# Attention and feed-forward layer on eight cores: order of the rotary angles, rotations in place in PSUM, and when the first scores start

**Profile.** How to read it: one execution, slowest core, us unless ns; L and a number is a source line. 1 busy time by engine, 2 the same in 40 slices (tenths; PEclk the granted TensorE clock), 3 DMA queues, 4 the chain that set the end, 5 groups by cost and what they waited for, 6 DMA issues and landing times.

```text
span 123.6 us, 2236 instructions; the slowest of 8 cores (121.9 to 123.6 us)
## 1 busy us (share of the span) xinstructions
PE 116.8 (95%) x752; PEld 99.7 (81%) x752; DVE 103.5 (84%) x237; ACT 64.9 (52%) x192; POOL 65.3 (53%) x71
## 2 busy tenths in 40 slices
PE   6899959997999999999999999999999999999990
PEld 6884428885688888889988999999999999988860
DVE  1799559899989676999898879999999999999032
ACT  4010359998587696878833547444444144451000
POOL 3304672888999926996791443333333846531000
PEclk9999999999999999999999999999999999999999
DMA  4899778459999299999960000455455400000004
GB/s 87 190 292 315 221 158 211 152 114 216 337 298 324 74 286 234 347 311 318 323 266 3 0 0 5 162 176 163 142 172 180 174 27 0 0 0 5 0 0 170
DMA packets 6295, 19.94 MB, mean 161 GB/s; under 512 B 747, under 2 KB 1515, under 8 KB 5867
## 3 DMA queue, kind: packets, MB, share of 16 engines
q1 hardware_dynamic: 4972, 15.79, 41.2%
q0 software_dynamic: 1024, 3.80, 11.5%
q10 hardware_dynamic: 288, 0.22, 0.6%
HBM read 19.28 MB, written 0.52 MB: 160 GB/s over the span
## 4 chain that ended last, share of the span: by engine, by line
PE 73%; DMA 10%; POOL 5%; DVE 3%; SPq 2%; ACT 2%; issue 1%; DVEq 0%; POOLq 0%
PE bank L994 48%; DMA wkv_raw<-wkv 10%; PE bank L1139 8%; PE bank L1121 5%; PE bank L1109 5%; PE bank L1011 3%; POOL rstd L367 2%; PE bank L1205 2%; POOL km L374 1%; SPq L293 1%; POOL rope_S L401 1%; DVE xgTL L738 1%; PE bank L1062 1%; ACT xgTH L505 1%; ACT sq L498 1%
## 5 line engine op out<-in xcount | busy, mean ns | idle before, releaser
L452 POOL TENSOR_TENSOR low<-full,high 128x512 fp32r<-128x512 f32 x16 | 21.3, 1335 | 27.6 <-ACT high L583 27.6
L583 ACT ACTIVATE high<-full 128x512 fp32r<-128x512 f32 x32 | 19.5, 631 | 22.4 <-DVE full L927 22.4
L932 DVE TENSOR_TENSOR low<-full,high 128x512 fp32r<-128x512 f32 x16 | 23.9, 1494 | 0.0
L994 PE MATMUL bank<-x1H,high 128*128 128x256 f32 x64 | 18.4, 287 | 0.0
L994 PE MATMUL bank<-x1H,low 128*128 128x256 f32 x64 | 18.0, 281 | 0.0
L994 PE MATMUL bank<-x1L,high 128*128 128x256 f32 x64 | 17.9, 280 | 0.0
L927 DVE SCALAR_TENSOR_TENSOR full<-int,s_up 128x512 f32<-128x512 int32 x16 | 15.8, 986 | 0.0
L994 PEld LDWEIGHTS bank<-x1H,high 128*128 128x128 f32 x64 | 12.1, 189 | 1.0 <-POOL low L452 0.5
L994 PE MATMUL bank<-high,x2H 128*128 128x512 f32 x32 | 12.6, 395 | 0.0
L994 PE MATMUL bank<-high,x2L 128*128 128x512 f32 x32 | 12.6, 394 | 0.0
L994 PE MATMUL bank<-low,x2H 128*128 128x512 f32 x32 | 12.6, 393 | 0.0
(11 more groups left out here) (175 smaller groups left out, 278.5 us busy)
## 6 DMA issues: line engine op xcount, KB each, us to landing
int<-w_steps SPq DMA_DIRECT2D x16, 512.0 KB, 10.6
wkv_raw<-wkv SPq DMA_DIRECT2D x2, 512.0 KB, 11.4
s_up<-s_up_in SPq DMA_DIRECT2D x1, 1024.0 KB, 9.6
upB<-up_b POOLq DMA_DIRECT2D x1, 1024.0 KB, 7.8
wo_raw<-wo SPq DMA_DIRECT2D x1, 1024.0 KB, 8.4
dnA<-dn_a POOLq DMA_DIRECT2D x1, 768.0 KB, 10.3
xT_raw<-xT SPq DMA_DIRECT2D x2, 256.0 KB, 5.1
wq_raw<-wq SPq DMA_DIRECT2D x2, 256.0 KB, 7.1
```

Of the source, the lines that this page charges most:

```text
L452: nc.gpsimd.tensor_tensor(low_w, full_w, high_w.bitcast(F32), ALU.subtract).then_inc(low_up, 1)
L583: nc.scalar.activation(half_of(slots[j % SLOTS][HIGH], half), half_of(slots[j % SLOTS][FULL], half), ACT.Copy).then_inc(high, 1)
L932: nc.vector.tensor_tensor(low_w, full_w, high_w.bitcast(F32), ALU.subtract).then_inc(low_dn, 1)
L994: mm = nc.tensor.matmul(dst, w, m, start=(first and i == 0), stop=(last and i == len(pairs) - 1))
```

**Timings so far.**

| what | us |
|---|---|
| time, median of 3 runs | 126.37 |
| the three runs | 125.49, 126.37, 139.31 |
| profiled execution, its own time | 125.43 |
| span of its slowest core | 123.6 (cores 121.9 to 123.6) |
| TensorE matmuls busy, share of the span | 116.8, 95% |
| VectorE busy | 103.5, 84% |
| ScalarE busy | 64.9, 52% |
| GpSimd busy | 65.3, 53% |
| granted TensorE clock, by core | 0.997 to 1.0 |

**Task.**

```python
def cond(x, Wq, Wk, Wv, Wo, q_norm_scale, k_norm_scale, k_blocks, v_blocks, block_tables, kv_lens):
    q, k, v = [heads of x @ W.T for W in (Wq, Wk, Wv)]
    q = _rope(_rms(q, q_norm_scale), pos)      # pos = kv_lens + arange(T)
    k = _rope(_rms(k, k_norm_scale), pos)
    # new keys and values go to pages block_tables[pos // 16]; several sequences may share pages
    k_blocks = k_blocks.at[blk, :, off, :].set(k)
    v_blocks = v_blocks.at[blk, :, off, :].set(v)
    k_all, v_all = k_blocks[block_tables], v_blocks[block_tables]
    scores = q @ k_all.T * 256 ** -0.5         # masked: pos - 256 < key position <= pos
    return softmax(scores) @ v_all @ Wo.T
# _rms: x * rsqrt(mean(x * x) + 1e-6) * (1 + scale)
# _rope: [x1 * cos - x2 * sin, x2 * cos + x1 * sin], angle = pos / 10000 ** (i / 32)
# ffn: 4-bit weights with scales for blocks of 64, biases, low-rank additions, ReLU between
out = x + ffn(cond(x, ...))
```

**Change tried.** On VectorE the angle arithmetic up to the rounded turns goes ahead of the first tokens' low part, and the low part of tokens 1 goes from amid the three subtractions of 2 pi behind them. The low parts of tokens 2 and 3 move behind the first key cosines and ahead of the query rotation. Products with cosine are written over their inputs in PSUM, and the halves of a key rotation too; the tiles `km1` and `krot` go. The sine products of query tile 0 and of key tile 2 move from VectorE to GpSimd. The query table carries the negative scale and the mask the other sign, so that the step which turned the norm factors goes. On ScalarE the first queries are copied ahead of tokens 0, their sums run in one piece, the second queries are copied ahead of rows 0, and the table load for Exp comes behind the first key sums. On TensorE the third tile's projection runs through between the transposes of keys 0 and 1, two dummy repetitions ahead of the first scores go, and these scores wait for the low parts only ahead of the products that read them.

```diff
@@ -146,7 +146,6 @@
         sm = [sa(f"sm{i}", [P, KQ * P]) for i in range(SM)]
         pt = [sa(f"pt{i}", [P, KQ * P]) for i in range(SM)]
         least, den, rden = [sa(n, [P, HEADS]) for n in ("least", "den", "rden")]
-        turned = sa("turned", [P, TT, H])
         rstd = sa("rstd", [P, KT + TT, H])
@@ -166,9 +165,10 @@
         xgT = [[sp_(f"xgT{p}{i}", [P, KD, P], F32R) for i in range(2)] for p in "HL"]
         old = sp_("old", [P, TT, ROW])
         sq = sp_("sq", [P, D])
-        qrow, qm1, qm2 = [[sp_(f"{n}{t}", [P, D]) for t in range(TT)] for n in ("qrow", "qm1", "qm2")]
+        qrow, qm2 = [[sp_(f"{n}{t}", [P, D]) for t in range(TT)] for n in ("qrow", "qm2")]
+        qm1 = sp_("qm1", [P, D])
         sqk = [sp_(f"sqk{i}", [P, NKV]) for i in range(2)]
-        km1, km2, krot = [[sp_(f"{n}{i}", [P, NKV]) for i in range(c)] for n, c in (("km1", 2), ("km2", 2), ("krot", KQ))]
+        km2 = [sp_(f"km2{i}", [P, NKV]) for i in range(2)]
         NA = TT + KT
         ang, turns, dist = [sp_(n, [P, NA, HALF]) for n in ("ang", "turns", "dist")]
         trig = sp_("trig", [P, 2, NA, HALF])
...
@@ -358,7 +358,7 @@
             def mask_of(t):
                 pool.wait_ge(before_ready, 1)
                 at = KQ * P + t * P
-                nc.gpsimd.tensor_tensor(mask[t][:], steep[:, 0:KQ * P], steep[:, at:at + KQ * P], ALU.subtract).then_inc(mask_ready, 1)
+                nc.gpsimd.tensor_tensor(mask[t][:], steep[:, at:at + KQ * P], steep[:, 0:KQ * P], ALU.subtract).then_inc(mask_ready, 1)
             def factor(row, n, step, done):
@@ -386,7 +386,7 @@
                     pool.wait_ge(cos_ready, 2)
                 else:
                     pool.wait_ge(sin_ready, 2)
-                nc.gpsimd.tensor_tensor(by_head(dst[t][:]), by_head(qrow[t][:]), rope[kind][:, t:t + 1, :].to_broadcast([P, H, HD]),
+                nc.gpsimd.tensor_tensor(by_head(dst[:]), by_head(qrow[t][:]), rope[kind][:, t:t + 1, :].to_broadcast([P, H, HD]),
                                         ALU.mult).then_inc(done, 1)
             def query_factor(t, step):
@@ -404,18 +404,20 @@
             key_sines(0)
             sines(0)
             key_factor(0, 2)
+            query_product(qm2[0], "S", 0, qm2_ready)
             key_sines(1)
             key_factor(1, 3)
+            key_sines(2)
             key_factor(2, 4)
             mask_of(0)
             query_product(qm1, "C", 1, qm1_pool)
-            query_product(qm2, "S", 1, qm2_ready)
+            query_product(qm2[1], "S", 1, qm2_pool)
             key_sines(KT - 1)
             key_factor(3, 5)
             pool.wait_ge(qm1_pool, 1)
-            pool.wait_ge(qm2_ready, TT)
-            a, b, o = [v.rearrange("p (h e d) -> p h e d", h=H, e=2) for v in (qm1[1][:], qm2[1][:], qrot[:])]
+            pool.wait_ge(qm2_pool, 1)
+            a, b, o = [v.rearrange("p (h e d) -> p h e d", h=H, e=2) for v in (qm1[:], qm2[1][:], qrot[:])]
             nc.gpsimd.tensor_tensor(o[:, :, 0, :], a[:, :, 0, :], b[:, :, 1, :], ALU.subtract).then_inc(qr_pool, 1)
             nc.gpsimd.tensor_tensor(o[:, :, 1, :], a[:, :, 1, :], b[:, :, 0, :], ALU.add).then_inc(qr_pool, 1)
             mask_of(1)
@@ -527,23 +529,24 @@
                 act.wait_ge(kv_neg_ready, 1)
                 nc.scalar.activation(steep[:, KQ * P:], steep[:, KQ * P:], ACT.Relu, bias=kv_neg[:]).then_inc(before_ready, 1)
+            queries_out(0)
             token_high(0)
             kv_weights_high(KD - 1)
-            queries_out(0)
-            query_sums(0, range(H // 2))
+            query_sums(0, range(H))
             token_high(1)
-            query_sums(0, range(H // 2, H))
+            queries_out(1)
             raw_rows(0)
-            token_high(2)
             act.wait_ge(angles, 1)
             nc.scalar.activation(trig[:, 0], dist[:], ACT.Sin, bias=half_pi[:], scale=-1.0).then_inc(trig_ready, 1)
             nc.scalar.activation(trig[:, 1], ang[:], ACT.Sin).then_inc(trig_ready, 1)
+            token_high(2)
+            key_sums(0)
             nc.scalar.activation(warm[:, 1:2], half_pi[:], ACT.Exp)
-            key_sums(0)
             raw_rows(1)
             token_high(3)
             key_sums(1)
+            positions_before()
             def key_high(t):
                 act.wait_ge(kT_ready, t + 1)
@@ -552,9 +555,7 @@
             raw_rows(2)
             key_sums(2)
-            positions_before()
             query_high(0)
-            queries_out(1)
             for t in range(KQ):
                 key_high(t)
             raw_rows(3)
@@ -752,29 +753,28 @@
             weights_low(1)
             until(batch)
             batch = then(nc.vector.tensor_tensor(gsel[:], gsel[:], iin[:, C_KVA:C_KVA + B].unsqueeze(1).to_broadcast([P, KT, B]), ALU.mult))
-            nc.vector.tensor_scalar(sc_qk[:, 0, :], cst[:, C_QS:C_QS + HD], 1.0, SCALE, ALU.add, ALU.mult).then_inc(qk_scales, 1)
+            nc.vector.tensor_scalar(sc_qk[:, 0, :], cst[:, C_QS:C_QS + HD], 1.0, -SCALE, ALU.add, ALU.mult).then_inc(qk_scales, 1)
             until(batch)
             batch = then(nc.vector.tensor_reduce(kvg[:], gsel[:], AX.X, ALU.add))
             nc.vector.tensor_scalar(sc_qk[:, 1, :], cst[:, C_KS:C_KS + HD], 1.0, None, ALU.add).then_inc(qk_scales, 1)
             until(batch)
             position = then(nc.vector.tensor_tensor(pos_f[:, TT:NA], kvg[:], gt_i[:], ALU.add))
-            token_low(0)
             until(position)
             angle = then(nc.vector.tensor_tensor(ang[:], pos_f[:].unsqueeze(2).to_broadcast([P, NA, HALF]),
                                                  cst[:, C_INV:C_INV + HALF].unsqueeze(1).to_broadcast([P, NA, HALF]), ALU.mult))
-            weights_low(2)
             until(angle)
             angle = then(nc.vector.tensor_scalar(turns[:], ang[:], 1.0 / TWO_PI, RND, ALU.mult, ALU.add))
+            until(angle)
+            angle = then(nc.vector.tensor_scalar(turns[:], turns[:], RND, None, ALU.subtract))
+            token_low(0)
+            weights_low(2)
             weights_low(3)
             until(angle)
-            angle = then(nc.vector.tensor_scalar(turns[:], turns[:], RND, None, ALU.subtract))
-            until(angle)
-            for i, part in enumerate(two_pi_parts()):
+            for part in two_pi_parts():
                 angle = then(nc.vector.scalar_tensor_tensor(out=ang[:], in0=turns[:], scalar=-part, in1=ang[:], op0=ALU.mult, op1=ALU.add))
-                if i == 1:
-                    token_low(1)
                 until(angle)
+            token_low(1)
             after(nc.vector.tensor_scalar(ang[:], ang[:], 3.1415925, -3.1415925, ALU.min, ALU.max))
             nc.vector.scalar_tensor_tensor(out=dist[:], in0=ang[:], scalar=-1.0, in1=ang[:], op0=ALU.mult, op1=ALU.max).then_inc(angles, 1)
@@ -789,50 +789,38 @@
                 nc.vector.tensor_tensor(o[:, :, 0, :], a[:, :, 0, :], b[:, :, 1, :], ALU.subtract).then_inc(done, 1)
                 nc.vector.tensor_tensor(o[:, :, 1, :], a[:, :, 1, :], b[:, :, 0, :], ALU.add).then_inc(done, 1)
-            def query_product(dst, kind, ready, done):
+            def query_cosines():
                 dve.wait_ge(q_out, 1)
-                dve.wait_ge(ready, 2)
-                nc.vector.tensor_tensor(dst[0][:].rearrange("p (h d) -> p h d", h=H), q_bank[0][:].rearrange("p (h d) -> p h d", h=H),
-                                        rope[kind][:, 0:1, :].to_broadcast([P, H, HD]), ALU.mult).then_inc(done, 1)
+                dve.wait_ge(cos_ready, 2)
+                heads = q_bank[0][:].rearrange("p (h d) -> p h d", h=H)
+                nc.vector.tensor_tensor(heads, heads, rope["C"][:, 0:1, :].to_broadcast([P, H, HD]), ALU.mult).then_inc(qm1_ready, 1)
             def rotate_queries():
                 dve.wait_ge(qm1_ready, 1)
                 dve.wait_ge(qm2_ready, 1)
                 dve.wait_ge(q_sums, H)
-                rotate(qrow[0][:], qm1[0][:], qm2[0][:], H, qr_ready)
+                rotate(qrow[0][:], q_bank[0][:], qm2[0][:], H, qr_ready)
             def keep_old_rows(t, cols, done):
                 nc.vector.copy_predicated(kvrow[:, t, cols], keep_old[:, t:t + 1].to_broadcast([P, NKV]), old[:, t, cols]).then_inc(done, 1)
             def key_cosines(t):
-                heads = lambda v: v.rearrange("p (g d) -> p g d", g=G)
                 dve.wait_ge(row_out, t + 1)
-                if t >= 2:
-                    dve.wait_ge(kr_ready, 2 * (t - 1))
                 dve.wait_ge(cos_ready, 1)
-                nc.vector.tensor_tensor(heads(km1[t % 2][:]), heads(kv_bank[t][:, 0:NKV]), rope["C"][:, TT + t:TT + t + 1, :].to_broadcast([P, G, HD]),
-                                        ALU.mult).then_inc(km1_ready, 1)
-
-
-            def key_sines(t):
-                heads = lambda v: v.rearrange("p (g d) -> p g d", g=G)
-                dve.wait_ge(kr_ready, 2 * (t - 1))
-                dve.wait_ge(km2_ready, t)
```

(60 more changed lines are left out.)

**Outcome.** The kernel now needs 0.82% more time.

The changed kernel takes 127.52 us (median of 18 runs, 126.05 to 128.94), the kernel before 125.81 us. The ratio is 1.0082 with a 95% interval of 1.0052 to 1.0112: slower, by about 1.0 us. The medians lie further apart than the ratio, because the ratio leaves out runs over 1.5% above the fastest.

What follows compares the result with a forecast made beforehand. It took a relay of rotated queries and keys between GpSimd, VectorE, ScalarE and TensorE to end last ahead of attention; -0.8 +0.4 +0.3, near -0.1 us, from about 125.9 gave 125.8 us, range 124.6 to 127.1.

Steps and rivals of the forecast that it cites:

- the two dropped dummy repetitions: On TensorE before the first scores: 0.55 us lost to dummies, to be won back by dropping them.
- ScalarE's copy of the queries: On ScalarE, queries copied ahead of tokens 0: predicted to cost 0.2 us.
- the rotated queries: Ahead of the query transposes: predicted near 29.3 us instead of 28.87, as GpSimd takes over a sine product.
- next to no net gain there: Up to the first pair's scores: predicted to end at 34.9 us against 35.0, near -0.1 us in all.
- GpSimd's extra product: First query sine product taken over by GpSimd: predicted 1.27 us, standing in front of key tile 1.
- -0.8 +0.4 +0.3: Predicted sum for the end of the first pair's scores: 0.8 us won, 0.4 and 0.3 us lost, near -0.1 us.
- costs of 0.2 and 0.5 us: 0.2 us for copying queries ahead of tokens 0; 0.5 us for the last keys' high part, no longer covered.
- GpSimd's chain: If it slips further, it delays keys 2, the mask and keys 3; with 2.2 us lost, 128.0 us; slower 0.05.
- everything behind the first scores: TensorE's own work after the first scores: predicted to stay as it is, moving only with those scores.

**Why the prediction was wrong.**

The forecast was 125.8 us, within 0.1 us of the kernel before, in a range of 124.6 to 127.1 us. Measured were 127.52 us and a ratio of 1.0082 [1.0052, 1.0112].

**The main cause: ScalarE's wait for the mask table, moved ahead of the copy of rows 2.** The forecast left this move out of its sum: it put nothing for it. In the kernel before the mask step started at 28.3 to 29.9 us, by when its data had landed on every core (25.8 to 28.5 us). In the changed kernel ScalarE comes to it at 26.9 to 27.4 us; the transfer, issued at 22.5 to 24.3 us behind the gathers and 3.2 to 5.3 us under way, lands at 28.8 and 29.1 us on two cores of eight and at 26.0 to 27.5 us on the six others. On the two, ScalarE idles 1.76 us, TensorE idles 1.07 to 1.09 us ahead of key transposes 2 (0.18 to 0.20 us on the six other cores), and the first scores start 16.70 and 16.99 us behind the first row projection, not 15.80 to 15.84 us. The slowest core sets the time, so two of eight are enough: the one that waited and kept its clock has a span of 124.4 us, the longest of the six others 123.8 us. With that one call put back the ratio fell from 1.0082 to 1.0023 [0.9997, 1.005]; with that one call moved in the kernel before, this took 129.47 us (four runs) against 125.68 us.

**On top of it, the clock.** The forecast counted the two dropped dummy repetitions as a gain of 0.55 us and put nothing for the clock. On the slowest core of the profiled execution the granted clock fell to 0.50, 1.2 GHz, right behind idle stretches of 1.09 and 0.52 us, and 14 dummy matmuls took 3.38 us instead of 1.89; the second pair of scores came 4.16 us behind the first instead of 2.55. Of 144 core spans of the changed kernel 11 show such a fall by their mean clock of 0.985 to 0.987, and the nine of 18 runs that hold one have a median of 127.95 us, the other nine 126.50 us. With the dummies put back and the mask wait left in, one core of 96 shows a fall, a deeper one with a mean of 0.974; with the mask table put back and no dummies, one of 88. With both put back it is two of 88; one of these was traced, and its clock fell at about 12 us, behind a wait of 3.27 us for weights that the change has no part in. As far as these counts tell, the changed kernel needs both idle stretches for the frequent fall (of the kernel before, 5 of 224 and 1 of 168 cores show one); which of the 11 cores fell at that place is not known but for the traced one. The kernel before with the mask call moved, which keeps its dummies, shows 7 of 24. Not every core with both idle stretches falls: another, with 1.07 and 0.52 us idle, kept a clock of 1.00. The Trainium skill, "TensorE: Matmul & The Clock Gate", Part 1 (the clock gate), says that the gate on this clock stands at full or at half rate by how busy the engine has been of late, and that its monitor runs free of the kernel, so that the same kernel can fare differently from run to run. The levels of 1.00 and 0.50 in the trace and the half of the runs that are hit agree with that; that it is the phase which decides between two such cores no run here shows.

**A smaller one: the angles ahead of the first low part.** The forecast put 0.2 us on the start of the first row projection, for ScalarE's copy of the queries, and nothing on VectorE's new order. That copy fitted into idle time on three cores, where the stretch stayed at 0.92 or 0.93 us. The three angle steps, about 1.0 to 1.1 us long in the chain, hold back the low part of tokens 0 where the tokens arrive soon after the positions: the projection started 1.18 to 1.69 us behind the first token transposes on five cores of eight, and 0.92 or 0.93 us on the others, as on all cores before. The cores whose index arithmetic ends late are among those hit. With this order alone in the kernel before, that stretch was 1.34 to 1.62 us on four cores and the time rose by 0.23% (ratio 1.0023, interval 1.0 to 1.0045), the mean span of all cores from 122.92 to 123.39 us; it was not won back by the first scores. Together with the mask wait this is about the shift of the runs without a fallen clock: 126.50 us after, 125.98 with the mask table back, 125.66 before, and 125.92 for the kernel before with the angles first. Putting the low part of tokens 0 back first, with the mask table back too, did not help the changed kernel: the stretch was 0.93 or 0.94 us on all cores, but the sines started 0.6 us later or more and the rotated queries with them, and the time was 126.20 us. In the kernel before the other low parts stand between the angle steps, and that was not restored.

**What held.** TensorE lost its dummies and the wait on low parts, got 0.52 us of waiting for the high part of keys 2 in exchange, and the rotated queries came about 0.4 us later: on cores without a mask wait the stretch from the first projection to the first scores is 15.80 to 15.84 us after and 15.61 to 15.87 us before. The forecast of next to no net gain there was right, GpSimd's extra product of 1.29 us and the rotations in PSUM included. Its terms hold less well than their sum: the dummies, a gain of 0.55 us by the forecast, gave nothing, as with them put back the scores start just as early behind the query transposes (5.01 to 5.03 us); from there to the scores 0.3 us was won in all (5.33 us before, 5.02 after). And the forecast's sum, -0.8 +0.4 +0.3, adds 0.3 us where it names costs of 0.2 and 0.5 us; with 0.7 it would have come out at +0.3 us, about a third of the 1.0 us measured. The way to a slower kernel that the forecast named, GpSimd's chain, didn't come about by its own work; its last factor was late because rows 2 were late.

**Open.** The changed kernel with mask table and dummies both put back measured 1.006 [1.0023, 1.0097], more than the 1.0023 of the mask table alone, while its profiled stretches show no loss. Averaged over all cores of the runs without a fallen clock, the span is 123.96 us after, 123.68 with the dummies alone put back, 123.63 with both, 123.52 with the mask table alone and 122.92 or 123.02 before. So with the dummies in place the mask wait is hardly to be seen in the mean, and without them it is 0.44 us; this was not settled. Nor was an extra 0.5 us in the last rounds of attention, seen on three of eight cores before, six of eight after and five of eight with the mask table back: TensorE idles there once for 0.29 to 0.38 us, at 56 to 60 us, for ScalarE's exponentials. The forecast took everything behind the first scores as unchanged; part of the last 0.3 us over the kernel before may stand here and not at the angles.

**What to carry to other kernels.**

A step that waits for a transfer must not stand on an in-order engine ahead of work on the critical path, unless the transfer has landed on every core: look up its landing, not only its length, on all cores, since the slowest sets the time. When operations are moved ahead on an engine, check what they now stand before: 1.1 us of steps that nobody needed yet held up the first operand of the busiest engine. Dummy matmuls that stand in a wait cost nothing here, and with them the clock fell on 1 of 96 cores, not on 11 of 144; before such dummies are taken out, add up the idle time that is then left around them. When a step of a woven order is put back alone, look at what now stands behind it: here the first operand came sooner and the sines later.

**What was not expected of the hardware.**

The clock fell on one core with idle stretches of 1.09 and 0.52 us ahead of it and not on another with 1.07 and 0.52 us in the same execution, and it held with a single stretch of 1.24 us whose successor was filled. The landing of one and the same 448 KB table varied over the cores by more than the slack that the kernel had for it: 26.0 to 29.1 us on the eight cores of the profiled execution after the change.
